# Expert blocks with another order of turns, splits and copies, and a later copy of the mixed sums in attention

## The edit

In an expert stage TensorE now does, for step q: up matmuls of block q, turn of the rows of block q + 1, turn of the results of block q - 2, down matmuls of block q - 1. Before, the two turns stood ahead of the up matmuls. ScalarE and VectorE split the rows of the next block, copy the result and weigh the rows between the steps of a block's hidden parts and no longer at the ends of a block. The shared blocks form a run of their own that ends before the first expert rows are turned. In attention the mixed sums are copied in steps 16 and 24, no longer 12 and 20.

```diff
+                def run(first, end):
+                    for q in range(first, end + 2):
+                        if q < end:
+                            go_up(q)
+                        if SHARED <= q + 1 < end:
+                            turn_x(q + 1)
+                        if q - 2 >= max(first, SHARED):
+                            turn_y(q - 2)
+                        if first <= q - 1 < end:
+                            go_down(q - 1)
+
                 pe.wait_ge(const_in, 48 if shared else 16)
-                if not shared:
-                    turn_x(0)
-                for q in range(JOBS + 2):
-                    if SHARED <= q + 1 < JOBS:
-                        turn_x(q + 1)
-                    if q - 2 >= SHARED:
-                        turn_y(q - 2)
-                    if q < JOBS:
-                        go_up(q)
-                    if 1 <= q <= JOBS:
-                        go_down(q - 1)
+                if shared:
+                    run(0, SHARED)
+                turn_x(SHARED)
+                run(SHARED, JOBS)
...
+                def run(first, end):
+                    split_x(first)
+                    for q in range(first, end):
+                        if q >= 2:
+                            act.wait_ge(y_mm, q - 1)
+                        for b in range(PARTS):
...
+                            if b:
+                                take_high(q, b - 1)
+                            if b == 2 and q + 1 < end:
+                                split_x(q + 1)
+                        take_high(q, PARTS - 1)
...
-                split_x(0)
-                for q in range(JOBS):
-                    if q + 1 < JOBS:
-                        split_x(q + 1)
-                    if q >= 2:
-                        act.wait_ge(y_mm, q - 1)
-                    for b in range(PARTS):
...
-                            if b:
-                                take_high(q, b - 1)
-                    take_high(q, PARTS - 1)
+                    run(0, SHARED)
+                run(SHARED, JOBS)
...
-                split_x(0)
-                for q in range(JOBS + 2):
-                    if q + 1 < JOBS:
-                        split_x(q + 1)
-                    if q < JOBS:
-                        for b in range(PARTS):
...
-                            if b:
-                                take_low(q, b - 1)
-                        take_low(q, PARTS - 1)
-                    if 1 <= q <= JOBS:
-                        take_y(q - 1)
-                    if q - 2 >= SHARED:
-                        weigh_rows(q - 2)
...
+                def run(first, end):
+                    split_x(first)
+                    for q in range(first, end + 2):
+                        weighed = q - 2 >= max(first, SHARED)
+                        if shared:
+                            if q < end:
+                                take_low(q, 0)
+                            if weighed:
+                                weigh_rows(q - 2)
+                            if q < end:
+                                take_low(q, 1)
+                            if q + 1 < end:
+                                split_x(q + 1)
+                            if q < end:
+                                take_low(q, 2)
+                            if first <= q - 1 < end:
+                                take_y(q - 1)
+                            if q < end:
+                                take_low(q, 3)
+                        else:
+                            if q < end:
+                                gate_hid(q, 0)
+                                gate_hid(q, 1)
+                                take_low(q, 0)
+                                gate_hid(q, 2)
+                                take_low(q, 1)
+                            if q + 1 < end:
+                                split_x(q + 1)
+                            if weighed:
+                                weigh_rows(q - 2)
+                            if first <= q - 1 < end:
+                                take_y(q - 1)
+                            if q < end:
+                                take_low(q, 2)
+
+                if shared:
+                    run(0, SHARED)
+                run(SHARED, JOBS)
...
-        TAKE = {12: 0, 20: 1}
+        TAKE = {16: 0, 24: 1}
```

More of the change, by code:

```diff
@@ L911, in take_high @@
                                    hid[0:widths[b], q % 2, b, :]).then_inc(high_ready, 1)
+                def run(first, end):
[4 more added lines that the diff above has]
+                        for b in range(PARTS):
+                            n = q * PARTS + b
+                            act.wait_ge(up_mm, n + 1)
+                            to, source = hid[0:widths[b], q % 2, b, :], up_ps[0:widths[b], n % UP_RING, 0, :]
+                            if shared:
+                                nc.scalar.activation(to, source, ACT.Gelu,
+                                                     bias=bias_of(q)[0:widths[b], b:b + 1]).then_inc(act_ready, 1)
+                            else:
+                                nc.scalar.activation(to, source, ACT.Silu).then_inc(act_ready, 1)
+                            if b:
[3 more added lines that the diff above has]
+                        take_high(q, PARTS - 1)
                 if shared:
                     act.wait_ge(const_in, 48)
-                split_x(0)
-                for q in range(JOBS):
-                    if q + 1 < JOBS:
-                        split_x(q + 1)
-                    if q >= 2:
-                        act.wait_ge(y_mm, q - 1)
-                    for b in range(PARTS):
[L922 to L929, removed]
-                        if b:
-                            take_high(q, b - 1)
-                    take_high(q, PARTS - 1)
+                    run(0, SHARED)
+                run(SHARED, JOBS)
             @block.gpsimd
@@ L986, in weigh_rows, with gate_hid @@
                                             gate, ALU.mult).then_inc(rows_ready, 1)
-                split_x(0)
-                for q in range(JOBS + 2):
-                    if q + 1 < JOBS:
-                        split_x(q + 1)
-                    if q < JOBS:
-                        for b in range(PARTS):
[L994 to L999, removed]
-                            if b:
-                                take_low(q, b - 1)
-                        take_low(q, PARTS - 1)
-                    if 1 <= q <= JOBS:
-                        take_y(q - 1)
-                    if q - 2 >= SHARED:
-                        weigh_rows(q - 2)
+                def gate_hid(q, b):
+                    n = q * PARTS + b
+                    dve.wait_ge(act_ready, n + 1)
+                    h = hid[0:widths[b], q % 2, b, :]
+                    nc.vector.tensor_tensor(h, h, up_ps[0:widths[b], n % UP_RING, 1, :],
+                                            ALU.mult).then_inc(hid_ready, 1)
```

## What the kernel has to compute

```python
x = x + _L0_gnn_ref(_layernorm(x), adj, adj, ...)       # filtered graph
x = x + _L0_ffn_ref(_layernorm(x)[None], ...)[0]        # experts 1
x = x + _L1_gnn_ref(_layernorm(x), ..., adj)            # attention, 8 heads
x = x + _L1_ffn_ref(_layernorm(x)[None], ...)[0]        # experts 2

def _L0_ffn_ref(...):            # D, F, E, K = 128, 512, 8, 2
    shared = gelu(x @ W1s + b1s) @ W2s + b2s            # every node
    ...                                                 # weights of the 2 best experts, summing to 1
    h = gelu(jnp.einsum('bsd,edf->bsef', x, W1p) + b1p)
    priv = jnp.einsum('bsef,efd->bsed', h, W2p) + b2p
    routed = jnp.einsum('bsed,bse->bsd', priv, mask)
    return shared + routed

def _L1_ffn_ref(...):            # hidden 341
    h = silu(h1) * h3            # h1 = flat @ w1, h3 = flat @ w3, by expert
    y = jnp.einsum('neh,ech->nec', h, w2)
    out = jnp.einsum('ne,nec->nc', gates, y)            # 2 best experts of 8
```

## The kernel as it stood

| | |
|---|---|
| median of 3 runs | 2342.22 us (2338.67 to 2346.37) |
| profiled execution | 2340.91 us, span 2339.1 us |
| busy over the span | PE 77%, DVE 60%, ACT 54%, POOL 15% |
| stretch of the first stage, 530 to 715 us | PE 148.79 of 185 us, ACT 116.53, DVE 102.45; PEclk 1.00 |
| stretch of the second stage, 2105 to 2300 us | PE 158.37 of 195 us, DVE 120.13, ACT 83.08; PEclk 1.00 |
| first and second turn of expert rows, first stage | 520.87 us (after 42.68 us idle, released by the DMA of the rows) and 528.46 us |
| waits of ScalarE (L1497) and VectorE (L1566) for mixed sums | 120.6 and 108.0 us, 16 copies each |
| idle time of PE before the attention matmuls of L1453 | 32.1 us, of which 20.4 for VectorE's L1560 |

### Its profile

How to read it: one execution, slowest core, us unless ns; L and a number is a source line. 1 busy time by engine, 2 the same in 40 slices (tenths; PEclk the granted TensorE clock), 3 DMA queues, 4 the chain that set the end, 5 groups by cost and what they waited for, 6 DMA issues and landing times. The chain is left out here.

```text
span 2339.1 us, 22136 instructions
## 1 busy us (share of the span) xinstructions
PE 1812.0 (77%) x7213; PEld 1011.0 (43%) x7213; DVE 1412.7 (60%) x2061; ACT 1267.1 (54%) x1527; POOL 344.3 (15%) x340
## 2 busy tenths in 40 slices
PE   7899977628884644999999999999999947028883
PEld 2433323526662222555545554555455414026652
DVE  2888872615553267767687677867786733116663
ACT  2344432626661267878777786868687703014441
POOL 0000002562442000000000000000000003543433
PEclk7999996769996766999999999999999966559996
DMA  5799954424654215101210031003000033225545
GB/s 215 234 316 312 313 190 179 172 72 134 198 188 126 80 74 183 62 19 38 89 41 23 28 99 41 23 11 116 23 26 34 1 131 152 107 60 173 184 158 149
DMA packets 136448, 279.25 MB, mean 119 GB/s; under 512 B 17113, under 2 KB 95577, under 8 KB 116761
## 3 DMA queue, kind: packets, MB, share of 16 engines
q1 hardware_dynamic: 126362, 257.36, 32.7%
q0 software_dynamic: 9984, 20.60, 2.5%
HBM read 209.66 MB, written 80.50 MB: 124 GB/s over the span
## 5 line engine op out<-in xcount | busy, mean ns | idle before, releaser
L1507 ACT ACTIVATE rows_picked<-rows_u,rows_big_gap 128x1024 fp8e4<-128x1024 f32 x640 | 682.8, 1137 | 45.0 <-PE rows_sel_ps L1453 29.4
L1453 PE MATMUL rows_sel_ps<-rows_picked,attn_vz 128*102 128x512 fp8e4 x2048 | 535.8, 383 | 32.1 <-DVE rows_sums L1560 20.4
L1616 DVE TENSOR_TENSOR rows_picked<-rows_picked,rows_edges 128x512 int32<-128x512 int32 x512 | 347.1, 685 | 115.2 <-ACT rows_picked L1507 99.3
L1453 PEld LDWEIGHTS rows_sel_ps<-rows_picked,attn_vz 128*102 128x102 bf16 x2048 | 256.1, 126 | 246.8 <-DVE rows_picked L1616 42.1
L1429 PE MATMUL rows_pair_ps<-rows_edges,attn_vz 128*102 128x512 fp8e4 x1024 | 303.2, 383 | 53.8 <-DMA rows_edges<-edge_bytes 53.8
L1548 DVE TENSOR_SCALAR rows_picked<-rows_u,attn_gap 128x1024 fp8e4<-128x1024 f32 x384 | 285.4, 743 | 44.9 <-PE rows_sel_ps L1453 42.6
L302 PE MATMUL graph_feat_ps<-graph_sim,graph_g 128*128 128x512 f32 x512 | 236.9, 606 | 11.1 <-ACT graph_sim L334 11.1
L616 POOL IOTA route_rank_i<- 128x256 int32 x2 | 0.9, 444 | 1524.6 <-issue 1132.6
L946 POOL DMA_INDIRECT sums<-ffn_y_rows,ffn_taken x184 | 177.1, 962 | 268.4 <-DVE ffn_y_rows L985 225.4
L1429 PEld LDWEIGHTS rows_pair_ps<-rows_edges,attn_vz 128*102 128x102 bf16 x1024 | 131.2, 128 | 177.4 <-issue 103.7
L1442 PE MATMUL rows_hole_ps<-rows_holes,attn_feats 128*128 128x512 fp8e4 x768 | 205.1, 379 | 0.0
(11 more groups left out here) (201 smaller groups left out, 2200.6 us busy)
## 6 DMA issues: line engine op xcount, KB each, us to landing
graph_adj<-adj SPq DMA_DIRECT2D x64, 1024.0 KB, 7.8
ffn_wts<-ffn_pack SPq DMA_DIRECT2D x23, 1066.0 KB, 5.3
ffn_wts<-ffn_pack SPq DMA_DIRECT2D x23, 1024.0 KB, 4.9
edge_bytes<-graph_edges SPq DMA_DIRECT2D x64, 256.0 KB, 7.9
rows_edges<-edge_bytes SPq DMA_DIRECT2D x64, 256.0 KB, 3.3
rows_u<-u_rows SPq DMA_DIRECT2D x16, 1024.0 KB, 4.6
ffn_slots<-spare_rows SPq DMA_DIRECT2D x2, 5980.0 KB, 24.2
ffn_taken<-ffn_slots SPq DMA_DIRECT2D x46, 260.0 KB, 5.6
```

The lines of the kernel that those rows point to most:

```text
L1453: last = nc.tensor.matmul(sel_ps[0:2 * PART, i, hf, :], vz[:, j, g, i * 2 * PART:(i + 1) * 2 * PART], mask(picked[:, (n * TILES + j) % RIN ...
L1507: last = nc.scalar.activation(mask(picked[:, (n * TILES + j) % RING, i, :]), u[:, g % 2, i, :], ACT.Relu, bias=big_gap[:, j, h:h + 1], sca ...
L1616: nc.vector.tensor_tensor(picked[:, (n * TILES + j) % RING, :, :], picked[:, (n * TILES + j) % RING, :, :], edges[:, j:j + 1, :].broadcast ...
```

## Forecast, written ahead of the run

TensorE was taken to set the pace in both expert stages, stopping once per block; 37 + 37 + 5 + 2 - 10 = 71 us less gave 2271 us, range 2254 to 2298.

## On the chip

The kernel now needs 3.4% less time.

The kernel after takes 2264.55 us (2260.5 to 2267.16) against 2342.22 us: ratio 0.9663, 95% interval 0.9645 to 0.968, so about 78 us less. The profiled execution has a span of 2263.1 us, 76.0 us less than before.

The account below looks back on a forecast made before the run.

Parts of the forecast that it names:

- The wait for the copy of the result: Both expert stages: TensorE's wait before the turn of results, 1.6 us a block over 23 blocks, vanishes; 37 us each stage.
- The weights that come late: Expert stages: weights due about 5.3 us into 6.5 us blocks return a few tenths' wait per block; within 10 us off.
- wait for split inputs: Second expert stage: a wait for split inputs may return as well; counted within the 10 us taken off.
- The shared blocks ahead of the expert rows: First expert stage: shared blocks end before scattered rows arrive; about 5 of 7.6 us between first two expert turns go.
- The later copy of the mixed sums: Attention: later copies take waits from ScalarE and VectorE, which TensorE hardly feels; 2 us gained.
- The strongest way to the other side: Both expert stages: closer blocks stretch weights' landing to 10 us, blocks near 9.2 us, about 2360 us; slower given 0.02.

## Looking back

### Why the prediction was right, and where its terms were off

The prediction was 2271 us, 71 us less, and the kernel took 2264.55 us, 78 us less. **The main cause of the gain is one move: the turn of the results to rows now stands behind the up matmuls and no longer ahead of them.** With that move alone, the other engines' steps, the shared blocks and attention left as they were, the kernel took 2273.44 us, 68 of the 79 us by the ratios to the kernel before (0.971 and 0.9663). With the turn alone put back into the changed kernel it took 2303.66 us.

- **The wait for the copy of the result, forecast at 37 us a stage.** TensorE goes through its list in order, and stood 1.6 us in each block for a copy that could only start when the down matmuls ended; the up matmuls behind it needed nothing of that copy. That was right, though the copy was not all of it: behind the copy (0.74 us, ended at 622.80) the turn also waited for VectorE to weigh an earlier block's rows (0.68 us from 622.72). In the second stage the wait fell from 33.2 us to 1.6, and 22 blocks became 37.1 us shorter (9.06 to 7.37 us each). In the first stage the wait went as well, but 22 blocks became only 22.1 us shorter (8.00 to 7.00 us), because of the next term.
- **The weights that come late, taken off at a few tenths a block, 10 us in all with a wait for split inputs.** The loop was right, its length was not. Weights of block r are asked for when the result of block r - 3 has been copied. The prediction counted 0.74 + 4.9 = 5.6 us from the copy's end to the landing. With a copy ended at 624.82 us, the request left at 625.57 and the matmuls that needed it began at 631.49, 6.67 us after the copy. What was left out is a second transfer: in the first stage a bias of 4 KB is requested 0.5 us behind the weights (626.11), the up matmuls wait for both, and the profile has the bias landed 5.3 us later, at 631.41. From the first up matmul of a block to the end of the copy within it are another 7.4 us (631.49 to 638.89). So two blocks take 14.1 us, 7.05 each, where 5.6 us would have given 6.5 by the same sum. With a fourth buffer for weights and bias in the first stage the block took 6.23 us, so the ring held back 0.77 us a block, 17 us of the stage, and the kernel took 2252.73 us, 12 us less; 22 blocks were then 39 us shorter than before, close to the 37 forecast. How much of the delay is the bias's alone was not tried. The second stage, where a place of the ring is one transfer, has blocks of 7.37 us and shows no such wait, and there the wait for split inputs did not come either: TensorE's waits in it name only 2.7 us for the gate and 1.6 us for the result.
- **The shared blocks ahead of the expert rows, forecast at 5 us.** Right: from the first turn of expert rows to the first copied result it is 15.7 us and was 20.1 us. With the turn of results alone moved it stayed 20.4 us, and with the rest of the change alone it was 15.5, so it belongs to the rest; the separate run of shared blocks was not tried by itself.
- **The later copy of the mixed sums, forecast at 2 us.** This step failed: TensorE was said hardly to feel it. With this edit alone the kernel took 2335.12 us, 5 to 12 us less by its ratio. ScalarE and VectorE had stopped for 7 to 8 us at each of the copies, and behind three of the eight pairs of copies TensorE then waited 2.0 us for masks; these 5.9 us went with the edit. They stood in the idle time that the prediction had before it (9.9 of TensorE's 32.1 us were for masks), and it priced 2 us. In attention, 12.8 us shorter after the whole change, about 7 us more go with four drops to a lower granted clock that the trace before has and the trace after has not; whether the copies caused these is open.
- **The strongest way to the other side, weights landing in 10 us.** It did not come: by the profile they land in a median of 5.0 us in the first stage, 4.9 before, and 5.5 in the second, 5.3 before, though the blocks follow closer.

That the total came out within 7 us is in part luck, as two misses nearly cancel: the first stage gave 26.5 us with its start, where 37 + 5 less most of the 10 taken off made about 32 to 35, and attention gave 3 to 11 us more than the 2 forecast.

The rest of the change without the move of the turn is worth 39 us (2342.22 to 2303.66), the move alone 68, and both together 78: they overlap, since the new order of VectorE's steps shortens the same wait (to 0.85 and 1.22 us a block) that the move removes. So what the spread of the other engines' steps adds to the move is little. With the turn moved and these steps left at the ends of the block, the first stage took 6.63 us a block, against 7.00 with everything changed; in the second it was 7.32 against 7.37. In the changed order the turn of rows stands between up and down matmuls (0.44 us, 627.65 to 628.09), so that the result, and with it the request for weights, comes later after the first up matmul: 7.40 us from there to the end of the copy, against 7.04 with the turn of results alone moved (603.63 to 610.67). That this is why the first stage lost 0.37 us was not tried by itself.

The Trainium skill, "Perfetto Trace Analysis", Optimization Strategy, says that a gap which repeats through a stretch of the kernel can mean that there are not enough buffers for the next tile. The traces here show one gap of that kind and one of another: the gap before the change was a matter of order and went with no buffer added, and the one that came behind it went with a fourth buffer for weights and bias (10.9 us of waits named "issue" to none).

### What to carry to other kernels

On an engine that works in order, look at what the instruction *behind* a repeating wait needs: if it needs nothing of what is awaited, put it ahead, and count the gain as the wait times the blocks. Then recompute the loop of the next resource at the shorter block, here request, landing and use of a ring of buffers, from the durations in the trace, and count to the last transfer that the user waits for, not to the largest: where the loop is longer than the work, it sets the new block. And a wait of an engine that runs ahead is not free because it runs ahead: look behind it for waits for what that engine makes before calling it hidden.

### What was not expected of the hardware

- A late DMA can stand in the waits as "issue": 10.9 us at 13 blocks of TensorE's up matmuls vanished with one more buffer of the ring.
- Where two transfers share a semaphore, the landing that the profile gives the first of them can be earlier than the moment that releases the engine: 630.47 us for the weights, and 631.49 us for the start of the matmuls that waited for them.
- The same waits at the end of an attention group, 1.3 us in total and 0.7 at most, were followed by a drop of the granted clock in some groups and not in others: 0.66 at 972 to 976 us before, and 1.00 at 945 to 949 us after. A drop costs about 1.8 us (0.03 of the clock over a stretch of 60 us).
